# Row numbers of two tiles in one word, and the packed places computed ahead of the expert loop

**Trace summary.** How to read it: one execution, slowest core, us unless ns; L and a number is a source line. 1 busy time by engine, 2 the same in 40 slices (tenths; PEclk the granted TensorE clock), 3 DMA queues, 4 the chain that set the end, 5 groups by cost and what they waited for, 6 DMA issues and landing times. The chain is left out here.

```text
span 1398.7 us, 22360 instructions
## 1 busy us (share of the span) xinstructions
PE 925.4 (66%) x6791; PEld 594.1 (42%) x6791; DVE 694.1 (50%) x2362; ACT 463.1 (33%) x970; POOL 481.6 (34%) x755
## 2 busy tenths in 40 slices
PE   3799998769977479936777761199912872488200
PEld 1233333234655269722233331199911651377200
DVE  5688888353223324355565523044433796465322
ACT  2378877632211112213455430022202551133000
POOL 2432440026410310224465314400054177433475
PEclk7599999968975689965688655599965995699655
DMA  6254653289999548313444200288812111356322
GB/s 203 65 172 149 188 176 101 90 353 419 418 381 407 229 132 237 113 53 98 143 153 141 92 31 28 86 225 236 232 45 56 42 60 50 91 167 185 85 53 68
DMA packets 122953, 218.62 MB, mean 156 GB/s; under 512 B 14714, under 2 KB 87180, under 8 KB 112980
## 3 DMA queue, kind: packets, MB, share of 16 engines
q1 hardware_dynamic: 111556, 196.71, 41.7%
q0 software_dynamic: 9216, 18.89, 4.6%
q10 hardware_dynamic: 2064, 1.57, 0.4%
HBM read 100.33 MB, written 116.39 MB: 155 GB/s over the span
## 5 line engine op out<-in xcount | busy, mean ns | idle before, releaser
L665 DVE TENSOR_REDUCE a_neg_max<-bank 128x1 f32<-128x512 f32 x256 | 163.0, 684 | 46.4 <-PE bank L860 44.3
L725 ACT ACTIVATE wb<-bank 128x512 f32<-128x512 f32 x256 | 145.1, 599 | 48.3 <-PE bank L882 47.8
L2046 POOL DMA_INDIRECT e_back<-rows_out,e_pos x48 | 45.5, 947 | 227.7 <-DMA rows_out<-e_y 213.7
L660 DVE CUSTOM_DVE_ANT_0 bank<-bank,a_tri 128x128 f32<-128x128 f32 (+1 forms) x256 | 84.3, 388 | 62.7 <-PE bank L855 62.1
L2290 PE MATMUL bank<-ident,e_xs 128*128 128x128 f32 x192 | 40.2, 293 | 105.1 <-DMA e_xs<-rows_in 61.4
L860 PE MATMUL bank<-a_KS,a_QS 48*128 48x512 bf16 x256 | 99.0, 420 | 10.3 <-issue 9.5
L882 PE MATMUL bank<-a_QS,a_KS 51*128 51x256 bf16 x512 | 94.0, 281 | 15.4 <-DMA a_QS<-a_m_rows 8.0
L2037 POOL DMA_INDIRECT rows_in<-xn,e_pos x48 | 46.5, 969 | 135.6 <-SPq L1116 86.7
L2365 DVE TENSOR_TENSOR e_hT<-e_silu,bank 128x512 f32<-128x512 f32 x64 | 44.0, 687 | 98.4 <-ACT e_silu L2341 83.7
L2341 ACT ACTIVATE e_silu<-bank 128x512 f32<-128x512 f32 x64 | 38.2, 597 | 161.1 <-PE bank L2304 161.1
L900 PE MATMUL bank<-wb,a_V 128*9 128x256 f32 x1024 | 80.2, 387 | 7.6 <-ACT wb L725 6.0
(11 more groups left out here) (338 smaller groups left out, 2099.5 us busy)
## 6 DMA issues: line engine op xcount, KB each, us to landing
rows<-wb SPq DMA_DIRECT2D x17, 4096.0 KB, 29.9
e_up_w<-in_f_w SPq DMA_DIRECT2D x64, 512.0 KB, 3.9
rows_in<-wa SPq DMA_DIRECT2D x8, 1024.0 KB, 9.3
wa<-in_f_w SPq DMA_DIRECT2D x8, 1024.0 KB, 7.7
rows_out<-e_y SPq DMA_DIRECT2D x32, 256.0 KB
a_KS<-a_k_dram SPq DMA_DIRECT2D x32, 192.0 KB
wa<-in_f_w SPq DMA_DIRECT2D x8, 768.0 KB, 7.0
wb<-in_f_w SPq DMA_DIRECT2D x8, 768.0 KB, 25.2
```

Source lines behind the costliest of these rows:

```text
L660: nc.vector.tensor_tensor_reduce(out=a_bank[n % 3][:, near], in0=a_bank[n % 3][:, near], in1=tri[:, :, :].rearrange("q n k -> q (n k)")[:, ...
L665: nc.vector.tensor_reduce(least, a_bank[(2 * n + t) % 3][:, :], AX.X, ALU.max, negate=True).then_inc(max_done, 1)
L725: nc.scalar.activation(E[:, h % EBUFS, 512 * u:512 * u + 512], b_bank[u][:, :], ACT.Exp).then_inc(exp_done, 1)
L2046: pool.indirect_dma_start(out=back[:, n % BACK, :], out_offset=None, in_=rows_out[:, :], in_offset=bass.IndirectOffsetOnAxis(ap=pos[:, n:n ...
```

**Old kernel.**

| what | us |
|---|---|
| device time, median of 3 runs | 1397.23 |
| profiled execution: its own time | 1400.64 |
| its span in the trace | 1398.7 |
| table's places finished on VectorE, before the loop | 1183.9 |
| last scatter on GpSimd begins | 1193.61 |
| GpSimd's drain behind the scatters (20.431 us long) ends | 1199.9 |
| first transposes of the loop | 1205.11 |
| last matmuls of the loop begin | 1302.04 |
| first gather behind the loop begins | 1307.32 |
| granted TensorE clock from 1201 to 1212 us | 0.54 of full |
| granted TensorE clock from 1230 to 1290 us | 1.00 of full |
| TensorE busy in 1230 to 1260 us | 27.06 of 30 |
| DMA share in 1260 to 1290 us | 0.67 |

**Reference program.**

```python
def _L3_ffn_ref(x, expert_sel, keys, values):
    N_HEADS = 4
    B, S, d = x.shape
    n_experts = keys.shape[0]
    xf = x.reshape(-1, d)
    N = xf.shape[0]
    logits = xf @ expert_sel.T
    sel = jax.nn.sigmoid(logits)
    sel_val, sel_idx = jax.lax.top_k(sel, N_HEADS)
    gates = jnp.zeros((N, n_experts), dtype=x.dtype)
    gates = gates.at[jnp.arange(N)[:, None], sel_idx].set(sel_val)
    h = jnp.einsum('nd,kde->nke', xf, keys)
    scores = jax.nn.relu(h) * gates[:, :, None]
    out = jnp.einsum('nke,kev->nv', scores, values)
    return out.reshape(B, S, -1)
...
x = x + _L3_ffn_ref(_layernorm(x, axis=-1), L3_ffn_expert_sel, L3_ffn_keys, L3_ffn_values)
```

**Modification.** The first row of a tile is now a multiple of 128 kept as a tile number below 2,048. VectorE folds the numbers of two neighbouring tiles into one word (first_pair). The loop reads one word for its two tiles, and takes both row numbers out of it with a shift and a mask each; the statement about the bounds skips their check at run time, which the earlier value_load with min_val and max_val did not. The four groups of packed places (dve_packed) stand directly behind the table in VectorE's stream, in the attention's block, and are gone from steps 1 to 4 of the loop.

```diff
--- before.py
+++ after.py
@@ -53,6 +53,7 @@
 TABLE = 128 * P
 REGION = N
 TABLE3 = E3 * REGION + E3 * P
+TILE_FIELD = 2048
 ZEROS = 2048
 ZERO_PIECES = 17
 ROUTED_SCALE = 2.5
@@ -1481,7 +1482,8 @@
         self.owner_mix = sb("owner_mix", [1, P], F32)
         self.owner = sb("owner", [1, P], I32)
         self.first_row_f = sb("first_row_f", [1, P], F32)
-        self.first_row = sb("first_row", [1, P], I32)
+        self.first_mix = sb("first_mix", [1, P // 2], F32)
+        self.first_pair = sb("first_pair", [1, P // 2], I32)
         self.loaded, self.step, self.const_bf = sem("r_loaded"), sem("r_step"), sem("r_const_bf")
         self.var, self.std, self.scaled = sem("r_var"), sem("r_std"), sem("r_scaled")
         self.turned, self.kept, self.logits, self.exped = sem("r_turned"), sem("r_kept"), sem("r_logits"), sem("r_exped")
@@ -1650,19 +1652,21 @@
         chain.add(v.tensor_scalar(table[:, 1:2], table[:, 0:1], float(self.last), None, ALU.min))
         chain.link(v.tensor_reduce(table[:, 2:3], cum[:, 2, :], AX.X, ALU.add))
         chain.link(v.tensor_tensor(table[:, 2:3], part, table[:, 2:3], ALU.subtract))
-        chain.link(v.tensor_scalar(table[:, 2:3], table[:, 2:3], float(P), None, ALU.mult))
-        v.scalar_tensor_tensor(out=table[:, 3:4], in0=table[:, 0:1], scalar=float(REGION), in1=table[:, 2:3],
+        v.scalar_tensor_tensor(out=table[:, 3:4], in0=table[:, 0:1], scalar=float(REGION // P), in1=table[:, 2:3],
                                op0=ALU.mult, op1=ALU.add).then_inc(self.table_done, 1)
         chain.link(v.reciprocal(self.gate[:, :, :], self.top[:, :, 0:self.K]))
         chain.add(v.tensor_scalar(self.gate[:, :, :], self.gate[:, :, :], -1.0, None, ALU.mult))
         dve.wait_ge(self.table_in, 32)
         quarters = P // 4
         fields = c.const[0:1, FIELD_AT:FIELD_AT + 4].unsqueeze(1).to_broadcast([1, quarters, 4])
-        chain.add(v.tensor_copy(self.first_row[:, :], self.first_row_f[:, :]))
+        pairs = self.first_row_f[:, :].rearrange("o (s j) -> o s j", j=2)
+        chain.add(v.scalar_tensor_tensor(out=self.first_mix[:, :], in0=pairs[:, :, 1], scalar=float(TILE_FIELD), in1=pairs[:, :, 0],
+                                         op0=ALU.mult, op1=ALU.add))
         chain.link(v.tensor_tensor(self.owner_mix[:, :].rearrange("o (s j) -> o s j", j=4), self.owner_row[:, :].rearrange("o (s j) -> o s j", j=4),
                                    fields, ALU.mult))
         chain.link(v.tensor_reduce(self.owner_row[:, 0:quarters], self.owner_mix[:, :].rearrange("o (s j) -> o s j", j=4), AX.X, ALU.add))
         v.tensor_copy(self.owner[:, 0:quarters], self.owner_row[:, 0:quarters])
+        v.tensor_copy(self.first_pair[:, :], self.first_mix[:, :])
         chain.link(v.tensor_tensor(self.delta[:, :], self.ends, self.tiles_f[:, :], ALU.subtract))
         chain.link(v.scalar_tensor_tensor(out=self.delta[:, :], in0=self.delta[:, :], scalar=float(P), in1=self.region[:, :],
                                           op0=ALU.mult, op1=ALU.subtract))
@@ -1891,6 +1895,8 @@
                 routes.dve_pick(dve, B - 1)
                 routes.dve_place(dve, B - 1)
                 routes.dve_table(dve)
+                for g in range(4):
+                    routes.dve_packed(dve, g)
 
             @block.gpsimd
             def _(pool):
@@ -2004,12 +2010,13 @@
         def columns(buffer, k):
             return buffer[:, k % 4, :].rearrange("p (j d) -> p j d", d=P)
 
-        def rows_at(eng, s, k, j):
-
-            n = 4 * s + (4 * k + j)
-            at = eng.value_load(routes.first_row[0:1, ds(n, 1)] if not isinstance(n, int) else routes.first_row[0:1, n:n + 1],
-                                min_val=0, max_val=TABLE3 - P)
-            return c.rows3[ds(at, P), :]
+        def two_tiles(eng, k, first):
+
+            v = eng.value_load(routes.first_pair[0:1, 2 * k + first // 2:2 * k + first // 2 + 1])
+            for j, at in ((first, v << 7), (first + 1, v >> 4)):
+                at = nc.s_assert_within(at & ((TILE_FIELD - 1) * P), 0, TABLE3 - P,
+                                        skip_runtime_bounds_check_because="tile numbers are counted from the table's own sums")
+                yield xs[:, k % 4, P * j:P * j + P], c.rows3[ds(at, P), :]
 
         def entry(eng, k):
 
@@ -2217,8 +2224,8 @@
                     if routes is None:
                         sp.dma_start(columns(xs, k), rows_of(c.rows_in, s + k)).then_inc(x_in[k % 4], 16)
                     else:
-                        for j in range(2):
-                            sp.dma_start(xs[:, k % 4, P * j:P * j + P], rows_at(sp, s, k, j)).then_inc(x_in[k % 4], 16)
+                        for tile, rows in two_tiles(sp, s + k, 0):
+                            sp.dma_start(tile, rows).then_inc(x_in[k % 4], 16)
 
                 def store(s, k):
                     sp.wait_ge(y_ready, s + k + 1)
@@ -2249,8 +2256,8 @@
             def _(pool):
                 def load(s, k):
                     need(pool, turned_x, s + k - 3)
-                    for j in range(2, 4):
-                        pool.dma_start(xs[:, k % 4, P * j:P * j + P], rows_at(pool, s, k, j)).then_inc(x_in_pool[k % 4], 16)
+                    for tile, rows in two_tiles(pool, s + k, 2):
+                        pool.dma_start(tile, rows).then_inc(x_in_pool[k % 4], 16)
 
                 def slot(s, k):
                     if alive(s, k, 3):
@@ -2376,8 +2383,6 @@
                             copy_up(dve, v.tensor_copy, k + 1, 2, up_w_dve)
                     if m.gated and alive(s, k):
                         multiply(k)
-                    if routes is not None and 1 <= k <= 4:
-                        routes.dve_packed(dve, k - 1)
                     if alive(s, k, -1):
                         keep_y(s, k - 1)
```

**Predicted.** The expert loop was taken as bound by VectorE's packed places in four early steps, then SyncE's queue, and afterwards by TensorE. 7.7 + 9.7 - 0.5, about 17 us, off 1397.2 us gave 1381 us, range 1373 to 1391 us.

**Outcome.** The edit saved 1.1% of the run time.

The kernel after takes 1382.0 us (median of 4 runs, 1378.28 to 1382.92), against 1401.02 us before (median of 4 runs, 1387.78 to 1408.22). The ratio is 0.9892, with a 95% interval from 0.9847 to 0.9938: about 15 us, a bit over 1%, and the interval reaches to both sides of 1%. The two medians lie 19 us apart, but each is taken over only four runs, and those of the kernel before spread over 20 us; the ratio is the figure to go by.

What follows compares the result with a forecast made beforehand.

Steps and rivals of the forecast that it cites:

- The sum: Whole kernel: 7.7 + 9.7 - 0.5, about 17 us less, from 1397.2 to 1381 us.
- four long steps: Early expert-loop steps where VectorE does the packed places: 4.26 us against 2.34 us, about 7.7 us together.
- the 23 steps behind them: Expert-loop steps from 1231.77 to 1296.59 us, paced by SyncE's queue: from 2.82 to 2.40 us each, 9.7 us saved.
- The pace of SyncE: SyncE's queue in the expert loop: one read fewer and checks skipped, a step falls some 0.5 us, 2.7 to 2.2.
- The pace afterwards: Expert loop after the change: bound by TensorE's 2.34 us, taken as 2.40 us a step for late transfers.
- The places: Packed places moved from four early loop steps to before the loop: about 1.9 us a step, 7.7 us saved.
- the branch in which the register work is not shortened: SyncE's step in the loop stays long: only the places' 7 us are gained, time 1390 us; no chance given.
- Room for the places: VectorE's idle 16.88 us before the loop holds four groups, some 12 us; disturbing GpSimd's scatters costs 0.5 us.
- The way to slower: TensorE gets the lower clock in the loop: twelve steps near 4.7 us add 28 us, near 1409 us; slower 0.04.

**Why the prediction was right.**

The main cause of the outcome: SyncE's queue issued two loads and a store per step of the expert loop and needed 2.72 us for it, where TensorE needs 2.2 to 2.45 us. The change took the queue's step down to 2.12 us, and the loop became bound by TensorE, whose matmuls now make up 91.9% of the chain of waits. The loop fell from 96.9 to 79.8 us. Of that, the new loads alone (two row numbers from one word, unchecked), with the packed places left in the loop, brought 9.5 us; the places alone, with the old loads, brought 5.4 us; the other 2.2 us come only with both. These are figures of one trace of each kernel. In device time the loads alone gave a ratio of 0.988 (0.9839 to 0.9921), which can't be told from the whole change.

- **The sum.** 17 us less was forecast, to 1381 us. Measured were 1382.0 us and a ratio of 0.9892 (0.9847 to 0.9938); by the traces, from the routing's last places to the end, it is 16.9 us. That both agree so closely owes something to terms that erred in opposite directions. The forecast had 7.7 us for four long steps, 9.7 us for the 23 steps behind them and nothing for the rest of the loop. In the two traces the four steps saved 6.8 us, the 23 steps 9.4 us, and the steps at the start and the end 0.9 us.

- **The pace of SyncE.** The forecast said that the 0.152 us register operation and the assertion behind each read were the bounds check, and that a step of SyncE would fall by 0.5 us to 2.2. Leaving out the check alone made exactly these operations disappear from the queue, and with the whole change the step fell by 0.60 us to 2.12 us. The mechanism was right. That SyncE and not GpSimd is the last wait was shown by putting the new loads on one engine only: on GpSimd alone the loop stayed at 91.5 us, as with the old loads (91.6); on SyncE alone it took 83.3 us. GpSimd is not free of weight, though: with its old loads the loop is 3.5 us longer than with the whole change. By the two traces 2.9 us of it lie in the 28 steps from the fourth transposes on (70.3 against 67.3 us), where GpSimd's load pairs are 2.3 to 2.7 us apart.

- **The pace afterwards.** 2.40 us a step was taken, as TensorE's 2.34 us and a little for transfers that come late; the mean of 28 steps is 2.41. The number holds, the reason does not, and that is luck: only one of these steps waited visibly for a transfer, for 0.77 us. TensorE goes at 2.22 us in one stretch and near 2.45 us in another, at the same granted clock of 1.00. In the slower one the up matmuls stand in the chain with up to 1.13 us instead of 0.89. What sets the longer step was not tried, and stays open.

- **The places.** 7.7 us was counted for four long steps of 4.26 us, against steps of 2.34 us. Three of them are that long; the first takes 3.55 us. Moved alone, the places saved only 5.4 us in the loop. With the old loads SyncE's queue needs 2.7 to 2.8 us for the steps that take their place: TensorE ran five early steps at 2.22 us on tiles loaded ahead and then waited for loads. This term was sized against the pace of the changed loop. For the sum of both parts that is the right base; for the branch in which the register work is not shortened it was not: that branch said 7 us, and the places alone gave 4.4 us from the last places to the end, and a ratio of 0.9966 (0.994 to 0.9992).

- **Room for the places.** The four groups were to take some 12 us of VectorE's idle time ahead of the loop. They took 11.3 us, and the idle time fell from 16.88 to 6.60 us. The cost to GpSimd's scatters was taken as 0.5 us. Four scatters, each next to one of the multiplies of the places, took 1.09, 1.23, 1.23 and 1.23 us instead of 0.96, which is 0.94 us; the way to the loop's first transposes grew by 0.5 us with the whole change, as the first tiles are loaded in less time, and by 1.1 us with the places alone. The Trainium skill, "SBUF — State Buffer", section "Who interferes with whom", says that a VectorE instruction with two SBUF inputs contends with a GpSimd instruction that reads SBUF. By that rule the trace agrees: the multiply has two such inputs and the reduction behind it, as long at 1.22 us, has one, and scatters that start during the reduction stay at 0.96 us. The same section tells of a probe in which a tensor_tensor did not stall a DMA; here the scatters beside one did take longer, and the measurement decides.

- **The way to slower.** A denser TensorE could have been granted the lower clock. It was not: the granted clock is 1.00 from 1211 to 1280 us, with TensorE busy for 29.03 of 30 us from 1230 to 1260 us.

The experiments corrected the reading of the new loads. Before them it was expected that the word's shifts and masks eat up the saved read, and that only the missing check counts. That fell: with the check removed and one read per tile SyncE's step was 2.45 us and the loop 83.5 us; with the word and a check it was 2.41 us and 81.2 us. Either half takes about 0.3 us off SyncE's step, and either alone brings it near TensorE's pace, so most of the gain comes with the first of them, whichever it is: 8.1 us in the loop for the missing check, 10.4 us for the word, 11.8 us for both, all against the places alone.

**What to carry to other kernels.**

A queue that only issues transfers can be the last wait of a loop: add up one step of its register reads, checks and issues from the chain of waits, and compare it with the step of the busiest engine. Once it nears that, further savings on the queue are worth little: with the places ahead of the loop, bringing SyncE's step from 2.76 to 2.41 us (and GpSimd's down with it) took 10.4 us off the loop, and going on to 2.12 us took off only 1.4 us. When two parts of a change act on the same steps, size each against the pace that the other leaves; here each alone gave less than it gave on top of the other (5.4 against 7.6 us for the places, 9.5 against 11.8 us for the loads).

**What the runs showed of the hardware.**

- A register read from SBUF on SyncE takes 0.27 to 0.28 us in the median. A read that begins 0.04 us behind a load issue took 0.31 and 0.37 us in the kernel with checks, and 0.56 to 0.61 us in the one without, where the 0.152 us operation and the assertion are gone from between the first read and that issue. Taking the checks off the queue (0.152 and 0.018 us with their gaps, some 0.25 us per tile) so gave only 0.27 us per step of two tiles. Why the read waits was not tried.
- The same statement of bounds costs differently by where it is applied: behind a plain read it was one operation of 152 ns and an assertion, behind a masked value one ALU operation of 38 ns and the assertion.
- The loop ran with a DMA share of 0.83 at 229 GB/s, against 0.63 at 176 GB/s in the same window before, and transfers from SyncE still landed in a median of 2.2 us (2.0 before).
